# The last step of the layer norms of a decoder layer, on GpSimd in place of VectorE

**Profiler page.** One profiled execution on the slowest core, in us unless ns is written; L12 is line 12 of the kernel. 1 busy time (PEld: TensorE's weight loads), 2 busy tenths in 40 slices (PEclk: granted clock), 3 DMA queues, 4 the chain that ended last, 5 costly groups with the idle time before them and its releaser, 6 DMA issues.

```text
span 290.0 us, 6252 instructions
## 1 busy us (share of the span) xinstructions
PE 242.5 (84%) x2040; PEld 182.6 (63%) x2040; DVE 213.8 (74%) x536; ACT 158.9 (55%) x379; POOL 152.9 (53%) x251
## 2 busy tenths in 40 slices
PE   3529888896997895994893979999999989999991
PEld 2313556574575574673462545778887989989991
DVE  6826854564665896784874698788888997999893
ACT  2360236374465483473472456687778559557670
POOL 8380141563364372471982880278444474778790
PEclk9995968799799998997799689999999999999998
DMA  6376626036016036048138311322331353325810
GB/s 183 82 190 151 192 61 163 2 99 153 3 53 167 6 98 176 3 113 215 61 118 190 103 57 53 119 73 59 83 81 39 78 102 86 91 76 118 153 41 18
DMA packets 24232, 28.34 MB, mean 98 GB/s; under 512 B 2760, under 2 KB 21512, under 8 KB 23048
## 3 DMA queue, kind: packets, MB, share of 16 engines
q1 hardware_dynamic: 23664, 27.69, 37.8%
q10 hardware_dynamic: 536, 0.26, 0.3%
HBM read 24.01 MB, written 3.74 MB: 96 GB/s over the span
## 4 chain that ended last, share of the span: by engine, by line
PE 41%; DMA 19%; DVE 13%; issue 13%; POOL 7%; SPq 2%; ACT 2%; POOLq 0%; ACTq 0%; DVEq 0%
DMA q_stack<-scratch_parts 14%; PE ps_s L638 8%; PE ps_o L501 8%; PE ps_t L481 5%; PE ps_s L458 5%; DMA w_down<-w_down_dram 3%; POOL h_full L1172 3%; PE ps_t L638 2%; PE ps_o L656 2%; DVE h_lo L870 2%; PE ps_a L563 2%; PE ps_a L656 2%; DMA scratch_parts<-k_parts 2%; DVE q_stack L855 1%; PE ps_s L452 1%
## 5 line engine op out<-in xcount | busy, mean ns | idle before, releaser
L736 DVE TENSOR_REDUCE row_max<-ps_s 128x2 f32<-128x384 f32 (+1 forms) x128 | 76.2, 620 | 45.6 <-PE ps_s L458 43.7
L915 ACT ACTIVATE probs<-ps_t 128x384 f32<-128x384 f32 (+1 forms) x128 | 68.1, 543 | 58.1 <-PE ps_t L481 57.0
L458 PE MATMUL ps_s<-k_stack,q_stack 96*128 96x192 bf16 (+1 forms) x256 | 51.3, 286 | 15.4 <-DMA q_stack<-scratch_parts 13.1
L481 PE MATMUL ps_t<-q_stack,k_stack 99*128 99x192 bf16 (+1 forms) x256 | 49.6, 277 | 1.3 <-DMA q_stack<-nm_t 1.1
L458 PEld LDWEIGHTS ps_s<-k_stack,q_stack 96*128 96x128 bf16 x256 | 24.4, 106 | 34.1 <-DMA q_stack<-scratch_parts 14.1
L1172 POOL TENSOR_TENSOR h_full<-q_stack,k_stack 128x256 f32<-128x256 f32 x35 | 29.7, 863 | 14.3 <-DVE q_stack L860 8.8
L501 PE MATMUL ps_o<-probs,v_ones 128*32 128x192 f32 (+1 forms) x512 | 35.2, 399 | 0.0
L1006 ACT ACTIVATE h_hi<-h_full 128x256 fp32r<-128x256 f32 x72 | 29.8, 414 | 8.5 <-POOL h_full L1172 8.4
L452 PE MATMUL ps_s<-band,ident_b 128*128 128x384 bf16 x64 | 24.5, 382 | 10.9 <-DMA q_stack<-scratch_parts 9.9
L870 DVE TENSOR_TENSOR h_lo<-h_full,h_hi 128x256 fp32r<-128x256 f32 x63 | 33.0, 524 | 0.6 <-ACT h_hi L1006 0.4
L1172 POOL TENSOR_TENSOR h_full<-q_stack 128x256 f32<-128x256 f32 x29 | 24.3, 848 | 15.0 <-DVE q_stack L855 8.3
(11 more groups left out here) (159 smaller groups left out, 554.9 us busy)
## 6 DMA issues: line engine op xcount, KB each, us to landing
k_stack<-scratch_parts SPq DMA_DIRECT2D x24, 192.0 KB
q_stack<-scratch_parts SPq DMA_DIRECT2D x8, 576.0 KB
k_stack<-scratch_w SPq DMA_DIRECT2D x35, 128.0 KB, 3.0
q_stack<-scratch_w SPq DMA_DIRECT2D x29, 128.0 KB, 2.9
w_gu<-w_gu_dram SPq DMA_DIRECT2D x9, 256.0 KB, 3.2
scratch_parts<-k_parts SPq DMA_DIRECT2D x24, 64.0 KB
scratch_parts<-q_parts SPq DMA_DIRECT2D x8, 192.0 KB, 2.2
w_down<-w_down_dram SPq DMA_DIRECT2D x9, 128.0 KB, 3.8
```

The source lines that it names most:

```text
L458: last = pe.matmul(dst[:, k * width:(k + 1) * width], q_stack[j % 3][0:KS_ROWS, h, qt * P:(qt + 1) * P], k_stack[j % 3][0:KS_ROWS, h, k0:k ...
L481: last = pe.matmul(dst[:, kt * width:(kt + 1) * width], k_stack[j % 3][0:KT_ROWS, h, kt * P:(kt + 1) * P], q_stack[j % 3][0:KT_ROWS, h, q0 ...
L736: dve.tensor_reduce(row_max[j % 2][:, qt, 2 * pair:2 * pair + 2], ps_s[unit % 2][:, 0:2 * width].rearrange("p (k w) -> p k w", k=2), AX.X, ...
L915: act.activation(probs[:, unit % PT_RING, 0:width], ps_t[unit % 2][:, 0:width], ACT.Exp, scale=SCALE).then_inc(exp_done, 1)
```

**Timings so far.**

- time, median of 3 runs: 289.51 us (288.67 to 289.58)
- the profiled execution: 291.79 us, span of its records 290.0 us
- busy TensorE: 242.5 us (84%)
- busy VectorE: 213.8 us (74%)
- busy ScalarE: 158.9 us (55%)
- busy GpSimd: 152.9 us (53%)
- mean granted TensorE clock: 0.926

**Reference program.**

```python
def _layernorm(x, axis=-1, eps=1e-05):
    m = jnp.mean(x, axis=axis, keepdims=True)
    v = jnp.var(x, axis=axis, keepdims=True)
    return (x - m) / jnp.sqrt(v + eps)

x = _layernorm(x + attn(x))          # 16 heads of 8, band of +-64 tokens
x = _layernorm(x + xattn(x, ctx))    # 16 heads of 8, rotary positions, all 256 keys
x = _layernorm(x + ffn(x))           # 16 experts, top 2 with sigmoid gates, and a shared one
```

**Patch.** The two tensor_scalar instructions of each norm, (z - mean) x rstd for each half of the 256 tokens, go from VectorE's list of tasks to GpSimd's. On GpSimd the task `ln` stands at its step of the tables, behind the band masking of that step and ahead of the weight split and the weighing of that step. (VectorE had it one step earlier in round 7, by the table `MOVED`, which has no entry for GpSimd.) Since y is now made on another engine, VectorE waits for y of the round before, ahead of writing z again.

```diff
                     else:
                         dve.wait_ge(y1_res_ready, b + 1)
                         res = y1_res
+                    if j:
+                        dve.wait_ge(y_ready, j)
                     ins = dve.tensor_tensor(z[:, :, :].rearrange("p n d -> p (n d)"), ps_e[:, 0:NT * D],
                                             res[:, b * NT:(b + 1) * NT, :].rearrange("p n d -> p (n d)"), ALU.add)
                     ins.then_inc(z_ready, 1)
                     dve.wait_ge(z_ready, j + 1)
                     layer_norm_stats(z, stats, mean_var, var_eps, NT, var_ready)
-                if name == "ln":
-                    dve.wait_ge(rstd_ready, j + 1)
-                    y = y1 if is_local(j) else y2
-                    for k in range(NT):
-                        last = dve.tensor_scalar(y[:, b * NT + k, :], z[:, k, :], mean_var[:, k, 0:1],
-                                                 rstd[:, k:k + 1], ALU.subtract, ALU.mult)
-                    last.then_inc(y_ready, 1)
-                    dve.wait_ge(y_ready, j + 1)
...
                     if j:
                         pool.wait_ge(y_ready, j)
                     pool.tensor_tensor(rstd[:, :], var_eps[:, :], half_neg[:, :], ALU.pow).then_inc(rstd_ready, 1)
+                if name == "ln":
+                    pool.wait_ge(rstd_ready, j + 1)
+                    y = y1 if is_local(j) else y2
+                    for k in range(NT):
+                        last = pool.tensor_scalar(y[:, b * NT + k, :], z[:, k, :], mean_var[:, k, 0:1],
+                                                  rstd[:, k:k + 1], ALU.subtract, ALU.mult)
+                    last.then_inc(y_ready, 1)
                 if name == "y_turn" and is_local(j):
                     pool.wait_ge(y_ready, j + 1)
```

**After the run.** Change in run time: +5.6%.

| | before | after |
|---|---|---|
| time, median of the runs | 289.54 us (4 runs) | 305.77 us (4 runs, 303.1 to 307.38) |
| ratio | | 1.056 (95% interval 1.046 to 1.067) |
| span of the profiled execution | 290.0 us | 302.7 us |

Slower by 16 us between the medians; the spans of the profiled executions differ by 12.7 us, as the one before took 2.3 us more than its median and the one after 1.1 us less. (Times here are medians of all runs and ratios leave disturbed runs out, so the two need not divide evenly.)

What follows compares the result with a forecast made beforehand. No single engine bounds the kernel where the change acts; TensorE's in-order queue waits for late y. Norm terms summed to +3.2 us, of which 1.3 us was kept after VectorE's payback: 290.8 us, range 289.0 to 292.8.

Steps and rivals of the forecast that it cites:

- the price on GpSimd: The moved instructions on GpSimd: 0.3 to 0.35 us each for 128 elements, 0.65 us a norm, without a hop from rstd.
- The sum by late turns: TensorE's turn of y (L605): changes in its lateness over norms 0 to 7 add up to +3.2 us.
- The payback: VectorE, busy 17.1 of 18 us around norm 7, takes back part with its freed time; 1.3 of 3.2 us is kept.
- the strongest rival: Expert stages: VectorE is the limit, its freed 6.6 us make up late turns, 288.5 us; chances 0.15 faster, 0.25 same.
- The direction: Whole kernel: slower, chance 0.60, against 0.25 for same and 0.15 for faster.
- the places where y is late: Turn of y: norm 0 loses 0.65 us, norm 1 0.3, norm 2 1.2, norm 5 1.1 and norm 7 1.3.
- Norm 4: Nothing stands between rstd and y on GpSimd; y comes at 164.85 instead of 167.1, the turn gains about 1.0 us.
- norm 3: Turn of y in norm 3: a gain of 0.4 us.

**Why the prediction was wrong.**

**The main cause.** y reaches TensorE late, and TensorE's queue, which runs in order, stops at the turn of y: 13.3 us of waits there against 2.4 before. y is late for two reasons that need each other. It stands in GpSimd's order behind band masking or expert weighing, and the two instructions take 1.60 us a norm. With y made right behind rstd, at the same 0.80 us an instruction, the kernel took 294.5 us, ratio 1.007 (1.3% by the medians of all runs). With y left in its late place, but an instruction of 0.30 us (multiply by 1 and add 0, which leaves the normalisation out), it took 293.5 us, ratio 1.010 (1.4% by the medians). Both together are 305.8 us, ratio 1.056. Either alone leaves 4.2 or 5.9 us of waits at the turn; together they are 13.3 us, in six of eight norms.

**The step that failed: the price on GpSimd.** The prediction estimated 0.3 to 0.35 us for an instruction, 0.65 us a norm, from rows of the weight split, the same instruction name on GpSimd (512 elements in 617 ns, 256 in 410 ns). Measured: 0.80 us, 1.60 us a norm. Those rows multiply by the constant 1 and add the constant 0; the moved line subtracts and multiplies, with both operands read per partition. At the same size and place, multiply and add took 0.30 us with constants and 0.45 with operands per partition, subtract and multiply 0.64 with constants and 0.80 with operands. The estimate was right for the instruction that it was read from, and that was another one. It put 0.95 us too little on each of eight norms, 7.6 us.

**The sum by late turns was the right mechanism, as far as it went.** It added up how much later TensorE's turn of y would start in each norm, and came to +3.2 us for the eight. With instructions of about the forecast price (0.30 us) at the changed place, the kernel's ratio was 1.010 (1.002 to 1.019), about 3.0 us, and in one profiled execution the turn moved, against the norm before it, within 0.8 us of the forecast in each norm: by +0.3, 0.0, +2.0, -1.2, -1.8, +1.5, +0.3 and +1.2. With the real price the profiled pair shows 12.7 us, and the medians 16: 3.2 + 7.6 explain 10.8 us of either, if every microsecond of price reached the end. It did not in each norm: forecast for norms 0 to 7 were +0.65, +0.3, +1.2, -0.4, -1.0, +1.1, 0 and +1.3 us, and the turn moved by +1.6, +2.2, +3.9, +1.1, -0.4, +2.0, +0.3 and +2.3. Norm 6 takes the price nearly without harm; norms 1 and 2 pay 1.9 and 2.7 us more than forecast, where the price alone is 0.95.

**A term was missing: TensorE's clock.** In the 4 us behind the late turns of norms 1 to 3 the granted clock is 0.58, 0.60 and 0.50, against 1.00 before, and the same products took 4.4 us longer there. With six products that nobody reads put into each of the first four waits, it is 1.00 in all three, and the kernel took 302.6 us (ratio 1.035 to 1.053, against 1.046 to 1.067 for the change): the idle wait is the cause of the fall, and some 3 us are its likely worth at the end, but the intervals overlap. The term hangs on the price: with the 0.30 us instruction at the same place the waits of norms 0 to 3 were 0.5 to 1.0 us, and the clock behind all four turns was 1.00. Part of norm 1's excess is another fall, ahead of its turn (0.50 from 96 to 99 us, where the kernel before had 1.00), behind a wait of 2.25 us for a transfer; no run shows that the change made it. The Trainium skill, "TensorE: Matmul & The Clock Gate", HAM oscillation, tells of a kernel in which TensorE's waits between bursts, there for transfers, put the next burst at the lower clock. The stretches behind norms 1 to 3 agree; those behind the waits of 1.93, 1.98 and 3.33 us in norms 0, 5 and 7 do not, with a granted clock of 1.00.

**The payback did not come.** The prediction cut 3.2 us to 1.3, since VectorE, nearly full around norm 7, would give back its freed time. VectorE's work fell by 5.6 us and its share of the span from 74 to 69%: the freed time became waiting. Its row maxima waited 53.2 us for TensorE's scores, 43.7 before; the scores stand behind the turn in TensorE's queue. So the strongest rival fell, by which 6.6 freed microseconds on VectorE (7.1 by the busy time of the 16 instructions) let TensorE make up every late turn, for 288.5 us: even with y made right behind rstd and the same work gone from VectorE, the kernel took 294.5 us.

**What held.** The direction, given a chance of 0.60, and the places where y is late: norms 0, 1, 2, 5 and 7. Norm 4 gains, but 0.4 us in place of 1.0; norm 3 lost 1.1 where 0.4 of gain was forecast, as y takes 1.6 us there in place of the 1.0 that VectorE needed. With only rounds 0 to 3 on GpSimd the kernel took 299.7 us (ratio 1.032): over half of the loss is made there. The turn of norm 3 is 7.7 us late and the end 8.6, so no later stage makes it up.

**What stays open.** How much of the loss at the end is the clock's: some 3 us by the filled waits, with intervals that overlap. Why subtract and multiply is dearer on GpSimd than multiply and add, and which of the two operations makes it so, was not separated. A layer norm as multiply and add, with -mean x rstd made beforehand, was not tried.

**What to carry to other kernels.**

Before work moves to another engine, find a row of the same operations with the same kind of operands on that engine; the same instruction at the same size took 0.30 us with multiply and add by constants and 0.80 us with subtract and multiply by operands per partition. If there is no such row, the range has to allow for that. Then follow the moved work's place in the new engine's order up to the reader that runs in order: what counts is whether place and price together bring the result in after the reader's arrival. Freed time on the engine that gave the work away is worth nothing if that engine waits for the reader.

**What the runs showed of the hardware.**

One tensor_scalar of 128 x 128 f32 on GpSimd, from SBUF to SBUF, median of the first four rounds' instructions:

| | constants | operands per partition |
|---|---|---|
| multiply, add | 0.300 us | 0.453 us |
| subtract, multiply | 0.642 us | 0.799 us |

VectorE's subtract and multiply with operands per partition took 0.342 us in the same rounds, so GpSimd's is 2.3 times as long. The Trainium skill, "GPSIMD Engine Reference", Engine selection, calls elementwise work with one input on GpSimd roughly line-rate and with two inputs about two times slower than VectorE. The moved instruction has one tensor as input. The 0.300 us of multiply and add, under VectorE's 0.342, fits the first; the 0.799 us does not, and here the measurement decides.

The clock fell behind waits of TensorE of 1.70, 2.39 and 1.92 us (norms 1 to 3), and did not behind those of 1.93, 1.98 and 3.33 us (norms 0, 5 and 7), where the granted clock of the next 4 us is 1.00. In the kernel with multiply and add with operands per partition it was 0.57 behind a wait of only 0.89 us (norm 1). The length of a wait alone doesn't tell whether the clock falls.
